# Gate scan on one core: the projection of image groups 6 and 7 issued in unit 2 instead of unit 3

### What is the reference?

```python
x_proxy = conv1x1(x, W_xd)                      # 96 channels -> 16; "projection"
ws, Ls, Us, Ds = (conv1x1(x_proxy, W) for W in (W_w, W_l, W_u, W_d))
xs = stack([x, x_t, flip(x), flip(x_t)])        # 4 directions
Gl, Gm, Gr = normalize_w(*thirds(ws))           # g / (|Gl| + |Gm| + |Gr| + eps)
# scan in chunks of 8 columns
hn = l * x + gl * h_up + gm * h + gr * h_dn
out = out * Us + xs * Ds
y = einsum('bdchw,d->bchw', out, w_m)
...
```

### Which lines change?

The second half of `project_px`, the corrections, becomes a function `remainders_px` of its own. For groups 0 to 3 and 4, 5 both are called one after the other as before. For groups 6 and 7 the fp32 matmuls are issued in unit 2, behind the corrections of 4 and 5, and the corrections stay in unit 3. ScalarE's, VectorE's and GpSimd's programs are untouched.

```diff
@@ project_px
                         if g == G - 1:
                             op.then_inc(px_done, 1)
+
+            def remainders_px(cs):
+
                 for c in cs:
                     pe.wait_ge(px_hi, c + 1)
                     pe.matmul(B8[PX_BANK[c]][:], minus[:], xb[:, c, :], start=False, stop=True, skip_group_check=True).then_inc(px_rest, 1)
@@ order of TensorE
             project_px(range(4))
+            remainders_px(range(4))
             gates(0)
             for u in range(8):
                 in_gates(u)
@@
                 if u == 3:
-                    project_px((6, 7))
+                    remainders_px((6, 7))
                     gates(4)
                 out_gates(u)
                 if u == 2:
                     project_px((4, 5))
+                    remainders_px((4, 5))
+                    project_px((6, 7))
                 elif u < 6:
                     gates(u + 2, (0,))
```

### Where does the old version spend its time?

One profiled execution on the slowest core, in us unless ns is written; L12 is line 12 of the kernel. 1 busy time (PEld: TensorE's weight loads), 2 busy tenths in 40 slices (PEclk: granted clock), 3 DMA queues, 4 the chain that ended last, 5 costly groups with the idle time before them and its releaser, 6 DMA issues.

```text
span 944.9 us, 20502 instructions
## 1 busy us (share of the span) xinstructions
PE 771.1 (82%) x7954; PEld 511.6 (54%) x7956; DVE 799.0 (85%) x2014; ACT 571.6 (60%) x854; POOL 240.0 (25%) x276
## 2 busy tenths in 40 slices
PE   2699999999999999999999968899877667433346
PEld 1477787787788777877777754376321111000113
DVE  7789999999999999999999953754369999899974
ACT  1377877787778777787777633223456665555133
POOL 6222222222222222222223211482121221222101
PEclk9699999999999999999999977788866655555667
DMA  8200000000000000002000000100003674666501
GB/s 236 66 2 3 1 2 2 2 2 2 2 2 2 2 1 2 2 2 109 1 2 1 3 1 1 51 0 1 2 0 68 124 139 80 127 133 129 105 0 34
DMA packets 11624, 34.14 MB, mean 36 GB/s; under 512 B 1880, under 2 KB 4360, under 8 KB 11272
## 3 DMA queue, kind: packets, MB, share of 16 engines
q0 software_dynamic: 5904, 21.24, 11.8%
q1 hardware_dynamic: 5623, 11.60, 4.0%
HBM read 10.81 MB, written 0.79 MB: 12 GB/s over the span
## 4 chain that ended last, share of the span: by engine, by line
PE 53%; DVE 33%; issue 5%; ACT 5%; POOL 1%; DMA 1%; POOLq 0%; DVEq 0%; ACTq 0%
PE narrow L1523 7%; DVE prod L1006 4%; PE wide L1444 4%; PE scores_a L1504 4%; DVE prod L1014 3%; PE scores_b L1504 3%; PE last L1602 3%; PE wide L1588 3%; DVE mx L613 3%; PE narrow L1553 2%; PE last L1575 2%; PE narrow L1456 2%; PE scores_a L1493 2%; DVE v L607 2%; DVE hst L1018 2%
## 5 line engine op out<-in xcount | busy, mean ns | idle before, releaser
L381 POOL TENSOR_TENSOR stb<-stb,neg_half 128x4 f32<-128x4 f32 x48 | 48.4, 1009 | 331.1 <-DVE stb L678 331.1
L1132 ACT ACTIVATE d<-d 128x768 f32<-128x768 f32 x96 | 80.7, 841 | 17.9 <-DVE d L625 17.3
L1523 PEld LDWEIGHTS narrow<-v,pt 128*64 128x64 f32 x2304 | 82.1, 142 | 16.5 <-issue 16.5
L1523 PE MATMUL narrow<-v,pt 128*64 128x54 f32 x2304 | 88.4, 229 | 0.0
L1786 PE MATMUL scores_b<-xb,gates_w 128*32 128x512 bf16 x192 | 27.3, 586 | 59.8 <-DVE yo L1026 51.9
L1148 ACT ACTIVATE ga<-wide 128x512 f32<-128x512 f32 x48 | 28.7, 597 | 67.6 <-PE wide L1588 67.5
L607 DVE COPY v<-narrow 64x96 f32<-64x96 f32 x192 | 49.0, 255 | 13.7 <-PE narrow L1456 11.0
L1132 ACT ACT_TABLE_LOAD x46 | 59.0, 1283 | 0.8
L1156 ACT ACT_TABLE_LOAD x46 | 59.0, 1283 | 0.8
L1444 PE MATMUL wide<-xa,wts 113*120 113x256 f32 x192 | 56.0, 415 | 0.8 <-ACT xa L1108 0.8
L376 POOL TENSOR_TENSOR sta<-sta,neg_half 128x4 f32<-128x4 f32 x48 | 53.1, 1106 | 13.6 <-DVE sta L566 13.6
(11 more groups left out here) (355 smaller groups left out, 2237.0 us busy)
## 6 DMA issues: line engine op xcount, KB each, us to landing
gsum<-mag POOLq DMA_DIRECT2D x14, 512.0 KB, 4.6
ysum<-yo POOLq DMA_DIRECT2D x7, 768.0 KB, 5.6
ysum<-xd POOLq DMA_DIRECT2D x6, 768.0 KB, 5.8
gsum<-mag POOLq DMA_DIRECT2D x14, 256.0 KB, 4.8
wts<-in_wpack SPq DMA_DIRECT2D x6, 442.0 KB, 6.7
sed_w<-in_sed_in SPq DMA_DIRECT2D x1, 2304.0 KB, 8.0
graw<-in_gates_in SPq DMA_DIRECT2D x1, 1152.0 KB, 5.1
x_all<-in_x_tok SPq DMA_DIRECT2D x8, 96.0 KB, 3.1
```

What stands on the lines that cost most here:

```text
L381: pool.tensor_tensor(st[n % 2].stb[:, 1], st[n % 2].stb[:, 0], neg_half[:, 0:TILES], ALU.pow).then_inc(rstd2, 1)
L1132: act.activation(d, d, ACT.Exp).then_inc(p_ready[u], 1)
L1523: op = pe.matmul(y_ps[64 * b:64 * b + 64, q * VO:(q + 1) * VO], t.pt[:, q, h, 64 * b:64 * b + 64], t.v[:, q, b, h * VO:(h + 1) * VO], star ...
```

### What were the times without the change?

| | |
|---|---|
| time, median of 3 runs | 945.12 us (939.54 to 948.25) |
| profiled execution: time / span | 946.73 / 944.9 us |
| mean granted TensorE clock | 0.856 |
| busy: TensorE / VectorE / ScalarE / GpSimd | 82% / 85% / 60% / 25% |
| chain that ended last, whole span: PE / DVE / issue / ACT | 53% / 33% / 5% / 5% |

### What was predicted before the run?

VectorE was taken to set the pace where the change acts; removing its wait, -3.63, plus 0.35 for late input gates gave -3.3 us, so 945.12 - 3.3 = 941.8 us, between 938 and 946.

### Did it help?

Change in run time: -0.53%.

| | before | changed |
|---|---|---|
| median of 20 runs each | 944.88 us (936.62 to 948.64) | 938.77 us (932.98 to 944.25) |
| ratio, changed to before | | 0.9947, 95% interval 0.9922 to 0.9972 |
| profiled execution: span | 944.9 us | 937.1 us |
| mean granted TensorE clock | 0.856 | 0.862 |

What follows compares the result with a forecast made beforehand.

Steps and rivals of the forecast that it cites:

- the wait of 3.63 us is all that can be gained: Before unit 4's gate sums, VectorE waits 3.63 us for ScalarE's guess; only this much of the earlier start can be cashed.
- A cost of 0.35 us for input gates that start late: In unit 3, the moved projection overfills TensorE's 5.84 us hole; input gates start about 0.35 us late and VectorE pays that.
- Unit 4's gates 5.8 us earlier: With the projection moved to unit 2, gates(4) start at 789.2 instead of 795.0 us, 5.8 us earlier.
- 4.78 were forecast: In unit 3, corrections of projections 6 and 7 start at about 786.1 us, when TensorE leaves the input gates, not 791.90.
- 2.2 us were forecast: At unit 4's guess, the part of the 5.8 us beyond VectorE's 3.63 us wait becomes slack: 2.2 us.
- The way to the other side: Longer or later projection holds unit 3's input gates, transfers eat the earlier start: 3.6 us wait kept, 0.5 lost, 945.6 us.
- the spread of the first three runs: Whole kernel: the three times before spread over 8.7 us, more than the effect, and so widen the forecast range.

### Why was the prediction right, and where its sizes were off?

What was forecast: VectorE, which refines the gate sums and runs the scan, sets the pace of the gate scan and stands idle only once, 3.63 us ahead of unit 4's gate sums, because the projection of groups 6 and 7 lies ahead of unit 4's gates; made in a pause of TensorE in unit 2 it removes this wait, less 0.35 us for input gates that start late, so 3.3 us less and 941.8 us in all. The outcome, 938.77 against 944.88 us, lies in the range. The main cause is that the wait is gone: in the profile of the changed kernel VectorE no longer waits there, and from VectorE's first operation on unit 0's gate sums to the end the kernel takes 225.99 instead of 229.54 us, 3.55 us less; a second profile of the changed kernel gave 226.08.

**That the wait of 3.63 us is all that can be gained: right.** Putting one third of the projection back to its old place brought back 0.21 us of wait, two thirds 1.93 us, all of it 3.63 us. The time from unit 2's first output product to unit 4's gates was 10.27, 11.98 and 13.68 us in these, always 10.05 or 10.06 us more than the wait. The wait is the length of that branch, less what VectorE's own work covers. TensorE's granted clock was 0.50 in unit 3 with one third put back, as in the kernel before, and still only 0.21 us of the wait returned: it is the length of the branch that counts, and the gain doesn't need the higher clock.

**A cost of 0.35 us for input gates that start late: did not arise.** The first of these gates did start 1.05 us behind the first output product of unit 2 (778.14 - 777.09) instead of 0.74 us (782.06 - 781.32), so 0.3 us late, near the 0.35 forecast. But VectorE was still busy with its own output products until 778.97 us and took the first input gate at 779.01, 1.92 us behind the first output product in both kernels. The step that failed is that VectorE, which waits for these gates, pays whatever they are late. There is a margin of a few tenths of a us and no more: with the projection made twice in the same place, the input gates were late by 5.1 us more, and VectorE waited 5.0 us for them.

**Unit 4's gates 5.8 us earlier: they were 6.7 us earlier** (13.68 - 7.00 us). Of the 0.9 us, about half is the late start that was absorbed: the corrections began 4.31 us behind unit 2's first output product, where 4.78 were forecast. The later input gates didn't slip with the first: the second group began 2.66 us behind that output product in both kernels (783.98 - 781.32 and 779.75 - 777.09). The other 0.4 us is TensorE's clock. The windows from the first correction to unit 4's gates, before and changed (stretch, busy time of PE, PEld, DVE, ACT and POOL, granted clock, DMA share, GB/s):

```profile
791.90:795.00 3.10, 2.18 (x4) 0.42 (x5) 3.10 (x17) 2.58 (x5) 0.00 (x0) 0.50 1.00 202
```

```profile
781.40:784.10 2.70, 1.38 (x11) 0.32 (x8) 2.70 (x4) 2.14 (x4) 0.00 (x0) 1.00 1.06 216
```

The granted clock, the last column but two, is 0.50 (1.2 GHz) in the one and 1.00 (2.4 GHz) in the other, and a correction took 0.39 instead of 0.61 us. This added only slack: the guess was ready 3.2 us ahead of its use, 2.4 us in the second profile, where 2.2 us were forecast. The Trainium skill, "TensorE: Matmul & The Clock Gate", Part 1, says that the clock is either halved or let through in full, by how busy TensorE has recently been. The traces agree on the two levels, and on the direction here: 0.50 in the kernel before, where TensorE had paused for 5.84 us ahead of the input gates, and 1.00 in the changed one, where it had not. How busy it was does not settle it alone, though: with the projection made twice in a row, a still longer unbroken run of work (6.20 of 6.20 us and 1.48 of 1.50 us busy, ahead of the corrections), the clock stayed at 0.50. With the projection made in both places, in unit 2 and again in unit 3, the second ran at 1.00, a pass every 0.43 instead of 0.85 us, and the wait was 0.39 us although the old place held all its work again.

**The way to the other side, that the transfers into the gate sums meet those of the outputs and eat the earlier start: it cost no time.** The two do meet now. The output transfer was issued at 786.00 us and landed 5.7 us later, and the first sum transfer was issued at 789.89. From the start of unit 4's gates to the guess it took 19.14 us (784.09 to 803.23), against 19.33 us before (795.00 to 814.33), and 19.85 us (784.88 to 804.73) in the second profile of the changed kernel. The 0.5 us more in that one came out of the slack; whether the transfers are its cause wasn't tried.

**The rest of the measured difference, 6.1 - 3.55 = 2.5 us, is best explained by scatter.** In the two profiles 4.25 us arose ahead of VectorE's first operation on unit 0's gate sums, where the order of work is the same. In one stage of the second layer alone TensorE was busy for 12.94 us with 100 matmuls at a clock of 0.61 in one and for 8.04 us at 1.00 in the other. The changed kernel shows both by itself: that stage took 7.4 us in its first profile and 12.3 us, at 0.61, in its second. Five more profiles, of other orders of work behind that point and of the changed kernel again, took 708.0 to 715.7 us up to it, and with the runs repeated the medians differed by 3.0 us (ratio 0.9969, 0.9948 to 0.9991). Both intervals hold 0.9962, which is 3.55 us. The same page of the Trainium skill, Part 1, says that the number of matmuls run at the lower clock differs between runs of one kernel; the two profiles of the changed kernel agree. Why the clock falls in that stage in some executions and not in others wasn't tried.

So the time that the change itself saves was forecast closely, 3.3 against 3.55 us. That the median came out at 938.77 and not near 941.8 us is then for the most part scatter; it lies only 0.8 us inside the range, and the range held it because it had been widened for the spread of the first three runs.

### What carries over to other kernels?

Where one engine sets the pace, look for the places at which it does wait, and move only what lies on the branch behind that wait into a hole of the engine that does it; the gain is the wait, not the length of what is moved. Here two thirds of the move took away nearly all of the wait (3.42 of 3.63 us). And where single executions scatter by more than the change is worth, cut both traces at the last instruction that the change leaves alone, and compare the stretches behind it: they gave 3.55 and 3.46 us (two profiles of the changed kernel against the one of the kernel before), where the medians gave 6.1 and 3.0 us.

### What did the runs show of the hardware?

Work added in a pause of TensorE was once followed by a faster stretch. In the profile of the kernel that makes the projection in unit 2 and again in unit 3, which is the kernel before with about 5.4 us more work on TensorE, the stretch from VectorE's first operation on unit 0's gate sums to the end was 226.34 us against 229.54, with the clock in unit 3 at 1.00 instead of 0.50. Its timed runs do not confirm that gain (ratio 0.9991, 0.9968 to 1.0015), so it is the observation of one execution.

And a longer run of work did not bring the higher clock. With the projection made twice in unit 2, these are the windows over the second of the two and over what followed, up to unit 4's gates:

```profile
781.70:787.90 6.20, 6.20 (x20) 2.23 (x18) 1.89 (x3) 2.19 (x3) 0.87 (x1) 0.50 0.47 95
787.90:789.40 1.50, 1.48 (x18) 0.31 (x16) 0.78 (x2) 1.08 (x2) 0.00 (x0) 0.50 0.65 131
789.40:794.20 4.80, 3.50 (x15) 0.64 (x17) 4.77 (x7) 2.14 (x4) 0.87 (x1) 0.50 0.10 19
```

TensorE was busy for 6.20 of 6.20 and 1.48 of 1.50 us, and was granted 0.50 throughout. What decides the clock at that point is open; it was not tried further, as it moves only slack here.
